# All 128 query rows in the fourth transpose of the attention probabilities

**Profiler page.** How to read it: one execution, slowest core, us unless ns; L and a number is a source line. 1 busy time by engine, 2 the same in 40 slices (tenths; PEclk the granted TensorE clock), 3 DMA queues, 4 the chain that set the end, 5 groups by cost and what they waited for, 6 DMA issues and landing times.

```text
span 425.5 us, 8573 instructions
## 1 busy us (share of the span) xinstructions
PE 404.1 (95%) x2812; PEld 364.7 (86%) x2812; DVE 259.8 (61%) x808; ACT 200.8 (47%) x540; POOL 189.3 (44%) x282
## 2 busy tenths in 40 slices
PE   3299999999999999999999999999999899999996
PEld 3157989898989889898989898988989779999996
DVE  2784666666666566666566666565676758763532
ACT  1146555554455455545555445545556343432430
POOL 0538753355245535532553354255525444713240
PEclk9999999999999999999999999999999969999999
DMA  7700014100300030002003010300010000000001
GB/s 235 248 1 2 1 27 161 51 27 0 113 0 25 0 111 0 25 8 103 25 0 99 12 25 0 111 0 25 0 39 0 1 2 2 2 1 26 25 2 51
DMA packets 7344, 16.82 MB, mean 40 GB/s; under 512 B 916, under 2 KB 2204, under 8 KB 7196
## 3 DMA queue, kind: packets, MB, share of 16 engines
q1 hardware_dynamic: 6336, 13.64, 10.1%
q10 hardware_dynamic: 988, 2.92, 1.9%
HBM read 15.50 MB, written 1.06 MB: 39 GB/s over the span
## 4 chain that ended last, share of the span: by engine, by line
PE 89%; DVE 6%; DMA 2%; ACT 1%; issue 1%; SPq 0%; DVEq 0%; ACTq 0%
PE bank L191 29%; PE bank L193 25%; PE bank L192 25%; PE bank L488 3%; DMA x_sb<-in_x 2%; PE bank L485 2%; PE bank L487 2%; PE bank L486 2%; PE bank L410 1%; DVE root L786 1%; PE bank L428 1%; DVE acc L796 1%; DVE root L784 1%; DVE root L785 1%; DVE stats L764 0%
## 5 line engine op out<-in xcount | busy, mean ns | idle before, releaser
L675 ACT ACTIVATE prob<-prob,nmax 128x176 f32<-128x176 f32 (+1 forms) x128 | 59.9, 469 | 90.6 <-DVE nmax L848 90.6
L277 POOL TENSOR_TENSOR prob<-prob,rinv 128x176 f32<-128x176 f32 x64 | 30.7, 480 | 151.7 <-DVE rinv L856 151.7
L862 DVE TENSOR_TENSOR pT_lo<-bank,pT_hi 128x432 fp32r<-128x432 f32 x64 | 38.9, 608 | 40.7 <-ACT pT_hi L681 40.7
L191 PE MATMUL bank<-hT_hi,wqk_hi 128*128 128x512 f32 x128 | 52.5, 410 | 0.0
L681 ACT ACTIVATE pT_hi<-bank 128x432 fp32r<-128x432 f32 x64 | 33.8, 529 | 35.4 <-PE bank L488 35.4
L193 PE MATMUL bank<-hT_hi,wqk_lo 128*128 128x512 f32 x128 | 50.3, 393 | 0.0
L836 DVE TENSOR_TENSOR qkT_lo<-bank,qkT_hi 128x512 fp32r<-128x512 f32 x64 | 43.7, 685 | 10.7 <-ACT qkT_hi L668 10.7
L192 PE MATMUL bank<-hT_lo,wqk_hi 128*128 128x512 f32 x128 | 50.1, 392 | 0.0
L668 ACT ACTIVATE qkT_hi<-bank 128x512 fp32r<-128x512 f32 x64 | 38.1, 595 | 14.3 <-PE bank L193 14.3
L848 DVE CUSTOM_DVE_ANT_0 prob<-bank,mask_sb 128x176 f32<-128x176 f32 (+1 forms) x128 | 43.7, 379 | 0.1
L856 DVE RECIPROCAL rinv<-rsum 128x2 f32<-128x2 f32 x64 | 10.6, 166 | 46.8 <-ACT prob L675 46.6
(11 more groups left out here) (115 smaller groups left out, 1216.9 us busy)
## 6 DMA issues: line engine op xcount, KB each, us to landing
wqk_raw<-in_wattn SPq DMA_DIRECT2D x8, 512.0 KB, 5.2
wffn_raw<-in_wffn SPq DMA_DIRECT2D x8, 384.0 KB, 3.3
wv_raw<-in_wattn SPq DMA_DIRECT2D x8, 256.0 KB, 5.3
wo_raw<-in_wattn SPq DMA_DIRECT2D x8, 256.0 KB, 2.7
wmod_sb<-in_wmod ACTq DMA_DIRECT2D x1, 1024.0 KB, 12.7
gates_bc<-gates_scratch ACTq DMA_DIRECT2D x1, 1024.0 KB, 4.6
out<-acc SPq DMA_DIRECT2D x8, 128.0 KB, 2.0
wmod_sb<-in_wmod ACTq DMA_DIRECT2D x1, 512.0 KB, 6.1
```

Of the source, the lines that this page charges most:

```text
L191: pe.matmul(psum, a_hi, b_hi, start=first, stop=False)
L277: pool.tensor_tensor(prob[:, r, 0, 0:REACH], prob[:, r, 0, 0:REACH], rinv[:, r, 0:1].broadcast_to([P, REACH]), ALU.mult)
L675: act.activation(p, p, ACT.Exp, bias=nmax[:, i % 2, t:t + 1], scale=-1.0, accum_out=rsum[:, i % 2, t:t + 1]).then_inc(exp_done, 1)
L862: dve.tensor_tensor(lo, pT_bank[:, 0:S + REACH], f(hi), ALU.subtract).then_inc(pT_lo, 1)
```

**Starting point.**

| what | value |
|---|---|
| time, median of 3 runs (lowest, highest) | 427.32 us (426.25, 427.65) |
| span of the profiled execution | 425.5 us |
| TensorE matmul busy | 404.1 us, 95% |
| TensorE weight load busy | 364.7 us, 86% |
| VectorE, ScalarE, GpSimd busy | 259.8 us, 200.8 us, 189.3 us (61%, 47%, 44%) |
| chain that ended last, TensorE's share | 89% |
| mean granted TensorE clock, share of full speed | 0.992 |

**Computes.**

```python
mod = (silu(c) @ wmod).reshape(4, 6, 1, 256)
sa, ca, ga, sb, cb, gb = (mod[:, i] for i in range(6))   # ga, gb: magnitude at least 0.25
h = layernorm(x) * (1 + ca) + sa
q, k, v = h @ Wq, h @ Wk, h @ Wv           # 16 heads of 128
scores = q @ k.T / sqrt(128) + mask        # |i-j| < 32, or i < 16, or j < 16; else -inf
x = x + ga * ((softmax(scores) @ v) @ Wo)
h = layernorm(x) * (1 + cb) + sb
x = x + gb * ((silu(h @ w_gate.T) * (h @ w_up.T)) @ w_down.T)
```

**Modification.** The fourth transpose of a unit reads the first 128 columns of all 128 rows of the second query tile, in place of its first 48 rows, and writes 128 columns of `pT_bank` in place of 48. Nothing else is changed: the copies out of the bank still read 432 columns (`S + REACH`), so the 80 added columns are written and not read.

```diff
                 pe.transpose(pT_bank[:, 0:P], pr[:, 0, P:S], ident[:, :])
                 pe.transpose(pT_bank[:, P:S], pr[:, 1, P:S], ident[:, :])
                 pe.transpose(pT_bank[:, S:S + P], pr[:, 0, 0:P], ident[:, :])
-                pe.transpose(pT_bank[:, S + P:S + REACH], pr[0:FAR, 1, 0:P], ident[0:FAR, 0:FAR])\
-                  .then_inc(pT_ready, 1)
+                pe.transpose(pT_bank[:, S + P:2 * S], pr[:, 1, 0:P], ident[:, :]).then_inc(pT_ready, 1)
```

**Effect.** The kernel now needs 3.9% less time.

The changed kernel takes 410.67 us (median of 4 runs, 409.71 to 411.39) against 427.14 us before (4 runs, 426.25 to 427.65): a ratio of 0.9609, with a 95% interval of 0.959 to 0.9629. It is 16.5 us faster although it transposes more.

What follows compares the result with a forecast made beforehand. The prediction took TensorE to bound the kernel through the attention stage, busy for 95% of the span. Its terms were 427.3 - 17.9 + 1.0 = 410.4 us, 8 times in 10 between 408.3 and 414.0 us.

Steps and rivals of the forecast that it cites:

- the price of the change to 48 rows and back: Attention transposes: TensorE drains on both sides of the 48-row one; four equal transposes save 0.28 us a unit.
- The price of 17.9 us: Gain on TensorE in the attention from four equal transposes: 0.28 us by 64 units is 17.9 us.
- The 1 us set aside for new waits: Attention product: with units shorter by 0.28 us, a new wait may appear now and then, about 1 us lost.
- all of it lies on the path: Transpose is one of 64 steps on TensorE's chain; costs and savings count in full unless another engine cannot keep up.
- The strongest rival: Gap belongs to the group's last transpose and semaphore, so stays; 80 more columns paid, 431.7 us; slower given 0.03.

**Why the prediction was right in its cause and a little off in its sizes.**

- **The main cause: a transpose of 48 rows among full ones makes TensorE change over to few rows and back, no weight load starts early across either change, and that cost 0.26 to 0.27 us a unit (read in 62 of the 64), about 16.6 us.** For the 16.5 us measured (427.14 to 410.67 us) nothing else is needed. With 64 rows in the fourth transpose the time stayed (428.1 us, ratio 1.0011, interval 0.9993 to 1.0028), with 80 rows it fell to 410.17 us (0.9602), so that it is a step and not a price by the row. With 48 moving columns in both, a plain matmul of all 128 rows took 416.75 us and one of 48 rows 436.81 us (one run each), so that the rows decide and not the columns.
- **The prediction read the gap as the price of the change to 48 rows and back; that held.** Made twice in a row, the small transpose cost only 3.7 us more (431.14 us against 427.44 us), 0.06 us a copy: the change is paid once for the pair. The trace shows where it is paid: at the change from full to 48 rows, and at the change back, a weight load starts together with its own matmul, while in the changed kernel it starts 0.11 us ahead, under the transpose before it. The Trainium skill has a drain at a change of the tiling mode (TensorEngine Tiling (Array Packing), Key Properties: "Mode switching requires drain"). The idle time of 0.17 us ahead of the 48-row load, gone with 80 rows, agrees; that the array changes its division is still a reading, as no record names the division.
- **The price of 17.9 us was over-sized.** It was 0.28 us a unit, taken as 0.83 us from the first transpose to the second matmul behind the group, less 0.55 us for four full transposes in the feed-forward stage. The four full transposes of the attention take 0.56 us, and where a projection with 512 columns follows, the gain is 0.26 us: 0.26 to 0.27 us a unit, 16.6 us. The rows are rounded to 0.01 us, and 0.01 us by 64 units is 0.64 us.
- **The 1 us set aside for new waits did not come.** TensorE waited 2.9 us for the low part of the transposed probabilities, against 2.5 us before, in two instances each time, both at the end of the attention and none in the steady units; with 80 rows in the fourth transpose, and units as short, it was 2.5 us. Two misses of opposite sign, 1.3 us too much gain and about 1 us too much loss, nearly cancel: the forecast of 410.4 us lies 0.3 us from the 410.67 us measured, nearer than its terms do, and that much is luck.
- **That all of it lies on the path held.** The attention is bound by TensorE, and the other engines only waited less, GpSimd 135.8 in place of 151.7 us for the sums' reciprocals.
- **The strongest rival, a gap that belongs to the last transpose and its semaphore and would have ended at 431.7 us, was wrong.** With the 48-row transpose second of the four, and a full one last with the semaphore, both gaps stood around the second (0.20 and 0.19 us to the next starts), and the load of the last started ahead of its matmul. That one run took 422.74 us, 4.7 us less than the kernel of before on the same chip: the way back into another transpose is about 0.045 us cheaper than into a matmul, 2.9 us in 64 units, and its clock was 1.000 where the kernel of before mostly had 0.992.

**What to carry to other kernels.**

A smaller matmul or transpose among full ones is not a saving by itself: look at the distances from start to start around it, and at whether its weight load still starts ahead of its own matmul. Where it does not, fill the operation up, if the rows are there and the result can be written without harm (here 80 of 128 rows were enough and 64 were not), or put the small ones next to each other so that the change is paid once (seen here for two in a row). Price such a change from the same sequence of full operations elsewhere in the trace, and keep the rounding of the trace's times in mind when a difference is multiplied by the number of units.

**What the runs showed of the hardware that was not expected.**

- The way in and the way out are not equal. Into the 48-row transpose 0.09 us are lost (0.20 in place of 0.11 us from start to start); out of it, to the second matmul behind, 0.41 us in place of 0.23 us, so 0.18 us.
- The way out depends on what follows: with a full transpose behind the small one the unit was 0.78 us in place of 0.83 us.
- A plain float32 matmul shows as two matmuls with two weight loads of the same operands: with 128 rows and 48 columns it cost 0.10 to 0.11 us a unit more than the full transpose with 128 columns, 416.75 (one run) against 410.67 us.
